# A mixture-of-experts block: from every expert on every token to tiles of tokens sorted by expert

## The diff under test

`moe` is written anew. Each token's expert is found as before; then its rank among the tokens of its expert is computed by two products (`below` counts tokens above it in its tile, `before` those of earlier tiles). GpSimd scatters each normalised row with its token number in a 129th column to the region of its expert in DRAM, by indirect DMA, 32 in all. The tail of each region is filled with rows of zeros whose token numbers lie past the real ones. VectorE builds a table of 40 tiles (`ROUTES` = 32 + 8, the most that 8 rounded-up groups can need, and always all of them): which rows, which expert. For each tile SyncE loads 128 rows at an address from a register; TensorE transposes them, multiplies by `w1` of the expert in a register (the tokens are now the stationary operand, 512 columns move), VectorE adds the bias, TensorE transposes the four blocks back, ScalarE applies the ReLU, TensorE multiplies by `w2`, VectorE adds `b2`, and GpSimd scatters the rows by token number to DRAM. After the last, the results are loaded batch by batch and added to `g.x`. All loops are unrolled. The biases are now loaded to all 128 partitions.

```diff
@@ -1547,239 +1547,383 @@
...
+ROUTES = T + E_
+REGION = B * N + P
+ROW = D + 1
+DEPTH, SLOTS = 4, 8
...
+def moe(nc, g, ins, scratch):
...
+        zT_bank, mid_bank = [pb(f"zT{i}") for i in range(2)], [pb(f"mid{i}") for i in range(2)]
+        midT_bank, y_bank = [pb(f"midT{i}") for i in range(2)], [pb(f"y{i}") for i in range(2)]
+        logits_bank, rank_bank = y_bank
+        w1, w2 = sb("w1", [P, E_, F_]), sb("w2", [P, E_, FT, D])
+        b1, b2 = sb("b1", [P, E_, F_]), sb("b2", [P, E_, D])
+        gate_w, gate_b, col = sb("gate_w", [P, E_]), sb("gate_b", [P, E_]), sb("col", [P, 2])
+        rows = sb("rows", [P, T, ROW])
+        zeros = sb("zeros", [P, 2 * E_, ROW])
...
-        choice, choiceT, choice_all = sb("choice", [P, NT, E_]), sb("choiceT", [E_, N]), sb("choice_all", [P, T, E_])
...
+        choice, before = sb("choice", [P, T, E_]), sb("before", [P, T + 1, E_])
...
+        got = sb("got", [P, SLOTS, ROW])
+        oneT, mid = sb("oneT", [P, 2, P]), sb("mid", [P, 2, F_])
+        midT, y = sb("midT", [P, 2, FT, P]), sb("y", [P, DEPTH, D])
+        back = sb("back", [P, 2, NT, D])
...
         @block.sync
         def _(sp):
...
             sp.dma_start(w1[:, :, :], ins["L0_ffn_w1"].rearrange("e p f -> p e f")).then_inc(experts_in, 16)
             sp.dma_start(w2[:, :, :, :], ins["L0_ffn_w2"].rearrange("e (f p) d -> p e f d", p=P)).then_inc(experts_in, 16)
+            sp.dma_start(b1[:, :, :].rearrange("p e f -> p (e f)"),
+                         ins["L0_ffn_b1"].rearrange("e f -> (e f)").partition_broadcast(P)).then_inc(experts_in, 16)
+            sp.dma_start(b2[:, :, :].rearrange("p e d -> p (e d)"),
+                         ins["L0_ffn_b2"].rearrange("e d -> (e d)").partition_broadcast(P)).then_inc(experts_in, 16)
+            sp.wait_ge(zeros_ready, 2)
+            spare = scratch.sorted[E_ * REGION:E_ * REGION + E_ * P, :].rearrange("(k p) c -> p k c", p=P)
+            sp.dma_start(spare, zeros[:, E_:2 * E_, :]).then_inc(zeroed, 16)
+            sp.wait_ge(tail_ready, 1)
+            for e in range(E_):
+                at = sp.value_load(tails[0:1, e:e + 1], min_val=e * REGION, max_val=e * REGION + B * N)
+                sp.dma_start(scratch.sorted[bass.ds(at, P), :], zeros[:, e, :]).then_inc(zeroed, 16)
+            sp.wait_ge(scattered, 16 * T)
+            sp.wait_ge(zeroed, 16 * (E_ + 1))
+            sp.wait_ge(table_ready, 1)
+            for i in range(ROUTES):
+                if i >= SLOTS:
+                    sp.wait_ge(y_out[i % DEPTH], 16 * ((i - SLOTS) // DEPTH + 1))
+                    sp.wait_ge(oneT_ps.sem, oneT_ps.made(i - SLOTS, 0))
+                at = sp.value_load(table[0:1, 0, i:i + 1], min_val=0, max_val=E_ * REGION + (E_ - 1) * P)
+                sp.dma_start(got[:, i % SLOTS, :], scratch.sorted[bass.ds(at, P), :]).then_inc(got_in[i % SLOTS], 16)
+            for s in range(DEPTH):
+                sp.wait_ge(y_out[s], 16 * (ROUTES // DEPTH))
+            for b in range(B):
+                if b >= 2:
+                    sp.wait_ge(added.sem, added.made(b - 2, 0))
+                sp.dma_start(back[:, b % 2, :, :], scratch.by_token[b * N:(b + 1) * N, :].rearrange("(k p) d -> p k d", p=P)
+                             ).then_inc(back_in[b % 2], 16)
...
         @block.gpsimd
         def _(pool):
...
+            pool.iota(rows[:, :, D:ROW].bitcast(I32).rearrange("p k o -> p (k o)"), pattern=[[P, T]], base=0,
+                      channel_multiplier=1).then_inc(ids_ready, 1)
+            pool.memset(zeros[:, :, :], 0.0).then_inc(zeros_ready, 1)
+            pool.wait_ge(zeros_ready, 1)
+            pool.iota(zeros[:, :, D:ROW].bitcast(I32).rearrange("p k o -> p (k o)"), pattern=[[P, 2 * E_]], base=B * N,
+                      channel_multiplier=1).then_inc(zeros_ready, 1)
...
+            pool.affine_select(out=below[:, :], in_=ones[:, :], compare_op=ALU.is_gt, fill=0.0, base=0, pattern=[[1, P]],
+                               channel_multiplier=-1).then_inc(built, 1)
+            pool.affine_select(out=upto[:, :, :], in_=upto[:, :, :], compare_op=ALU.is_ge, fill=0.0, base=0,
...
+            def scatter(b):
+                pool.wait_ge(dest_ready.sem, dest_ready.made(b, 0))
+                for k in range(b * NT, (b + 1) * NT):
+                    pool.indirect_dma_start(out=scratch.sorted[:, :], out_offset=bass.IndirectOffsetOnAxis(dest[:, k:k + 1], 0),
+                                            in_=rows[:, k, :], in_offset=None).then_inc(scattered, 16)
+            for i in range(B + 2):
+                if i < B:
+                    reciprocal_std(i)
+                if i >= 2:
+                    scatter(i - 2)
+            for b in range(B):
+                pool.tensor_tensor(g.x[:, b * NT:(b + 1) * NT, :], g.x[:, b * NT:(b + 1) * NT, :], g.z[:, b * NT:(b + 1) * NT, :],
+                                   ALU.add).then_inc(summed.sem, 1)
+            for i in range(ROUTES):
+                pool.wait_ge(y_sb.sem, y_sb.made(i, 0))
+                pool.wait_ge(got_in[i % SLOTS], 16 * (i // SLOTS + 1))
+                ids = got[:, i % SLOTS, D:ROW].bitcast(U32)
+                pool.indirect_dma_start(out=scratch.by_token[:, :], out_offset=bass.IndirectOffsetOnAxis(ids, 0),
+                                        in_=y[:, i % DEPTH, :], in_offset=None).then_inc(y_out[i % DEPTH], 16)
...
         @block.vector
         def _(dve):
...
+            def choose(b):
+                at = slice(b * NT, (b + 1) * NT)
+                dve.wait_ge(logits_ps.sem, logits_ps.made(b, 0))
...
+                did(dve.tensor_tensor(choice[:, at, :], logits[:, :, :], bc(best[:, :], E_), ALU.is_equal))
+                settle()
+                for k in range(b * NT, (b + 1) * NT):
+                    last = dve.tensor_tensor(before[:, k + 1, :], before[:, k, :], choice[:, k, :], ALU.add)
+                    if k + 1 < (b + 1) * NT:
+                        did(last)
+                        settle()
+                last.then_inc(chosen.sem, 1)
+            def destine(b):
+                at = slice(b * NT, (b + 1) * NT)
+                dve.wait_ge(rank_ps.sem, rank_ps.made(b, 0))
+                did(dve.tensor_tensor(place[:, :, :], rank_bank[:, 0:NT * E_].rearrange("p (k e) -> p k e", k=NT),
+                                      region[:, :].unsqueeze(1).broadcast_to([P, NT, E_]), ALU.add))
+                settle()
+                did(dve.tensor_tensor(place[:, :, :], place[:, :, :], choice[:, at, :], ALU.mult))
+                settle()
+                did(dve.tensor_reduce(placed[:, :], place[:, :, :], AX, ALU.add))
+                settle()
+                dve.tensor_copy(dest[:, at], placed[:, :]).then_inc(dest_ready.sem, 1)
...
+            def tabulate():
+                dve.wait_ge(counted, 1)
+                did(dve.tensor_copy(count[:, :], logits_bank[:, 0:E_]))
+                settle()
+                dve.tensor_tensor(tails[:, :], count[:, :], region[:, :], ALU.add).then_inc(tail_ready, 1)
+                did(dve.tensor_tensor(over[:, :, :], bc(count[:, :], T), steps[:, :].unsqueeze(1).broadcast_to([P, E_, T]), ALU.is_gt))
...
+            for i in range(B + 2):
+                if i < B:
+                    take_moments(i)
+                if 1 <= i <= B:
+                    affine(i - 1)
+                if i >= 2:
+                    destine(i - 2)
+                if i < B:
+                    normalise(i)
+                if 1 <= i <= B:
+                    choose(i - 1)
+            tabulate()
+            dve.wait_ge(experts_in, 64)
+            for i in range(ROUTES + 2):
+                if i < ROUTES:
+                    dve.wait_ge(oneT_ps.sem, oneT_ps.made(i, 0))
+                    dve.tensor_scalar(oneT[:, i % 2, :], zT_bank[i % 2][:, 0:P], col[:, 0:1], col[:, 1:2], ALU.mult,
+                                      ALU.add).then_inc(oneT_sb.sem, 1)
+                if 1 <= i <= ROUTES:
+                    e = dve.value_load(table[0:1, 1, i - 1:i], min_val=0, max_val=E_ - 1)
+                    dve.wait_ge(mid_ps.sem, mid_ps.made(i - 1, 0))
+                    if i - 1 >= 2:
+                        dve.wait_ge(midT_ps.sem, midT_ps.made(i - 3, 0))
+                    dve.tensor_tensor(mid[:, (i - 1) % 2, :].unsqueeze(1), mid_bank[(i - 1) % 2][:, :].unsqueeze(1), b1[:, bass.ds(e, 1), :],
+                                      ALU.add).then_inc(mid_sb.sem, 1)
+                if i >= 2:
+                    e = dve.value_load(table[0:1, 1, i - 2:i - 1], min_val=0, max_val=E_ - 1)
+                    dve.wait_ge(y_ps.sem, y_ps.made(i - 2, 0))
+                    if i - 2 >= DEPTH:
+                        dve.wait_ge(y_out[(i - 2) % DEPTH], 16 * ((i - 2) // DEPTH))
+                    dve.tensor_tensor(y[:, (i - 2) % DEPTH, :].unsqueeze(1), y_bank[i % 2][:, 0:D].unsqueeze(1), b2[:, bass.ds(e, 1), :],
+                                      ALU.add).then_inc(y_sb.sem, 1)
+            for b in range(B):
```

(186 more changed lines are left out.)

117 lines of the change are left out of this document (35 added, 82 removed).

## The program it belongs to

```python
hn2 = _layernorm(x, ln2_g, ln2_b).reshape(-1, h)          # 4096 tokens x 128
logits = hn2 @ gate_w + gate_b                            # 8 experts
idx = jnp.argmax(logits, axis=-1)
mid = jax.nn.relu(jnp.einsum('th,ehf->etf', hn2, w1) + b1[:, None, :])   # f = 512
y = jnp.einsum('etf,efh->eth', mid, w2) + b2[:, None, :]
moe = y[idx, jnp.arange(hn2.shape[0])]
return x + moe.reshape(b, s, h)
```

## Baseline

| | before |
|---|---|
| median of 3 runs | 3066.42 us (3056.89 to 3066.65) |
| the profiled execution's own time | 3060.84 us |
| its span in the profile | 3059.1 us |
| busy: TensorE (PE) | 2537.9 us, 83% |
| busy: VectorE (DVE) | 1841.3 us, 60% |
| busy: ScalarE (ACT) | 1411.0 us, 46% |
| busy: GpSimd (POOL) | 1129.0 us, 37% |

### Its profile

How to read it: one execution, slowest core, us unless ns; L and a number is a source line. 1 busy time by engine, 2 the same in 40 slices (tenths; PEclk the granted TensorE clock), 3 DMA queues, 4 the chain that set the end, 5 groups by cost and what they waited for, 6 DMA issues and landing times. The chain is left out here.

```text
span 3059.1 us, 49485 instructions
## 1 busy us (share of the span) xinstructions
PE 2537.9 (83%) x14365; PEld 1306.4 (43%) x14365; DVE 1841.3 (60%) x3650; ACT 1411.0 (46%) x2706; POOL 1129.0 (37%) x731
## 2 busy tenths in 40 slices
PE   4516989865588888799999899699999999999962
PEld 2306878752122222477777644133333333333322
DVE  4553353548577776222222166488888888888856
ACT  2301322211276676333333366266666666666640
POOL 4612131324000000000000000288888888888864
PEclk8758999977599999799999999699999999999985
DMA  2332212105211110100000088522222222222200
GB/s 99 138 90 79 73 37 72 36 9 153 76 36 33 37 37 20 56 1 0 0 0 0 29 278 285 147 71 71 71 70 70 70 70 70 70 70 70 70 11 28
DMA packets 232577, 206.83 MB, mean 68 GB/s; under 512 B 57948, under 2 KB 212740, under 8 KB 232212
## 3 DMA queue, kind: packets, MB, share of 16 engines
q1 hardware_dynamic: 224020, 205.07, 22.6%
q10 hardware_dynamic: 8448, 0.53, 0.2%
HBM read 114.79 MB, written 89.39 MB: 67 GB/s over the span
## 5 line engine op out<-in xcount | busy, mean ns | idle before, releaser
L934 DVE TENSOR_REDUCE maxima_l<-max_l 128x1 f32<-128x512 f32 x1024 | 673.8, 685 | 141.8 <-PE max_l L1010 115.8
L974 ACT ACTIVATE probs_l<-exp_l 128x512 f32<-128x512 f32 x1024 | 580.9, 600 | 340.2 <-PE exp_l L1023 328.7
L907 POOL TENSOR_TENSOR part_sums_l<-probs_l 128x1024 f32<-128x1024 f32 x256 | 623.6, 2436 | 183.0 <-ACT probs_l L974 173.5
L1010 PE MATMUL max_l<-k_stack_l,q_stack_l 96*128 96x512 f16 x1024 | 405.5, 396 | 54.6 <-DMA k_stack_l<-scratch_qk_l 25.5
L1023 PE MATMUL exp_l<-q_stack_l,k_stack_l 100*128 100x512 f16 x1024 | 392.1, 385 | 0.0
L1216 DVE TENSOR_REDUCE maxima_l<-max_l 128x2 f32<-128x1024 f32 x256 | 304.6, 1221 | 106.0 <-PE max_l L1300 105.0
L1252 ACT ACTIVATE probs_l<-exp_l 128x512 f32<-128x512 f32 x512 | 282.3, 598 | 140.1 <-PE exp_l L1314 138.5
L1717 ACT ACTIVATE mid_e<-mid_ps_e,b_e 128x512 f32<-128x512 f32 x256 | 175.9, 687 | 295.4 <-PE mid_ps_e L1776 294.9
L1010 PEld LDWEIGHTS max_l<-k_stack_l,q_stack_l 96*128 96x128 f16 x1024 | 99.8, 98 | 440.7 <-DVE maxima_l L934 394.6
L1691 DVE SCALAR_TENSOR_TENSOR x_res<-y_ps_e,choice_all_e,x_res 128x128 f32 (+1 forms) x256 | 72.3, 344 | 353.9 <-PE y_ps_e L1760 353.7
L1058 PE MATMUL pv_bank_l<-probs_l,v_ring_l 128*32 128x512 f32 x2048 | 274.0, 607 | 0.3 <-issue 0.3
(11 more groups left out here) (256 smaller groups left out, 3519.2 us busy)
## 6 DMA issues: line engine op xcount, KB each, us to landing
scratch_qk_l<-parts_g SPq DMA_DIRECT2D x128, 256.0 KB, 2.2
q_stack_l<-scratch_qk_l SPq DMA_DIRECT2D x192, 128.0 KB, 2.7
k_stack_l<-scratch_qk_l SPq DMA_DIRECT2D x192, 128.0 KB, 2.8
scratch_packs<-pack_a SPq DMA_DIRECT2D x32, 640.0 KB, 4.6
pack_b<-scratch_packs SPq DMA_DIRECT2D x32, 640.0 KB, 5.6
scratch_v_l<-v_g SPq DMA_DIRECT2D x32, 512.0 KB, 3.6
v_ring_l<-scratch_v_l SPq DMA_DIRECT2D x64, 256.0 KB, 3.0
scratch_stack_l<-parts_c SPq DMA_DIRECT2D x96, 128.0 KB, 2.3
```

The costliest lines, as they stand in the source:

```text
L907: pool.tensor_tensor(part_sums[:, i, h, :, :], probs[:, i, h, 0:2, :], probs[:, i, h, 2:4, :], ALU.add).then_inc(pair_sum.sem, 1)
L934: dve.reduce_max(maxima[:, s % 2, at % NT, at // NT:at // NT + 1], max_ps[at % 2][:, :], AX).then_inc(max_taken.sem, 1)
L974: act.activation(probs[:, i, at // NT, at % NT, :], exp_ps[exp_bank(s, at)][:, :], ACT.Exp, scale=a.scale).then_inc(prob_tile.sem, 1)
L1010: pe.matmul(max_ps[at % 2][:, :], qs[0:SHIFT_ROW, s % RING, h, k * P:(k + 1) * P], ks[0:SHIFT_ROW, s % RING, h, :], start=True, stop=True) ...
```

## Expected

TensorE was taken to bound the stage, some 494 us with none hidden. Tiles 172, preparation 80, constants and table 20 and reading back 20 sum to 292 us, some 200 us less: 2865 us, range 2825 to 2950.

## Timing with the edit

Faster: a run takes 7.9% less time than it did.

The changed kernel takes 2821.20 us (median of 4 runs, 2817.66 to 2823.08) against 3061.65 us before (4 runs, 3056.16 to 3066.65): the ratio is 0.9214, 95% interval 0.9195 to 0.9234. The profiled execution took 2821.84 us, with a span of 2820.1 us.

The account below looks back on a forecast made before the run.

Parts of the forecast that it names:

- its prices: Expert stage on TensorE: 0.91 us a 512-column product, 0.23 us a 128-column product, 0.165 us a transpose; 2.67 us a tile.
- about 9 us a batch, 80 us with filling: Preparation before the tiles, no longer hidden: small VectorE operations, normalising, GpSimd power and hops to TensorE, summed per batch.
- 1.6 us more, or 4.3 us: Tile loop: TensorE waits for VectorE's order and register loads, added to 2.67 us a tile; times 40, 172 us.
- Constants and table, 20 us: Around the preparation: constants, the table and the end of the scatter add 20 us.
- the way back, 20 us: After the last scatter: reading the results back and adding them adds 20 us.
- The way to the other side, 7 us for an indirect store: Both loops: 72 stores occupy GpSimd 7 us each, 504 us pacing them; kernel about 3136 us; chance of slower 0.04.

## Review

### Why the prediction was right in direction and wrong in size

The prediction was 2865 us, range 2825 to 2950; the kernel took 2821.2 us. The direction held, the sum of the stage was 41 us too high, and the time fell just below the range.

**The main cause of the gain is the number of expert products.** Before, every one of 64 pairs of batch and expert was computed, 473.0 us of TensorE with nothing beside it; after, 40 tiles need 93.6 us of products. That fewer pairs carry the gain was shown on the kernel before: with 2 of its 8 experts computed (their ReLUs and multiply-adds left out with the products of the other six) and nothing sorted, its stage fell from 493.2 to 231.8 us and the kernel took 2793.6 us (one run) instead of 3055.8 us. ReLUs and multiply-adds did not limit the kernel before, whose TensorE was busy in all 410 us of the steady stretch. The prediction said this, and its prices held to about 6%: 0.91, 0.23 and 0.165 us for a wide product, a narrow one and a transpose made 2.67 us a tile, and with register loads and the handover both removed the loop ran at 2.53 us a tile with TensorE busy 99%.

**Where the rest of the gain went.** Products fell by 379 us, the stage by 242. The difference of 137 us is work and waiting that products used to hide or that did not exist: transposes, waits in the tile loop, a preparation that stands alone, and the way back. A tile costs 3.81 us (with the loop run twice the stage grew by 152.3 us for 40 more tiles), twice the 7.39 / 4 = 1.85 us that the old arrangement paid for the same products on 128 tokens. Sorting pays here because it computes 40 such pieces and not 256. Even 40 is one too many, contrary to what the description of the change says: what is added to round eight groups up to whole tiles of 128 is at most 8 x 127 rows and, as 4096 is a multiple of 128, itself a multiple of 128. So it is at most 7 tiles, 39 in all, and the last tile's 3.8 us never serve a token.

**The step that failed: the preparation, "about 9 us a batch, 80 us with filling".** It measured 6.2 us a batch and 54.2 us, 26 of the 41 us. The prediction added the hops to TensorE and the power on GpSimd to VectorE's work. The program works on three batches at a time, so they run beneath it: VectorE was busy 43.2 of 51 us, and waited 1.8 us for the power and 3.1 us for TensorE in the whole preparation. With 0.80 us a batch moved from VectorE to ScalarE the spacing only fell to 6.15 us, and VectorE's wait for GpSimd's power grew from 1.8 to 6.6 us in all. So VectorE and GpSimd are both nearly full, and what one gives up the other keeps: four indirect stores at 1.27 us from one to the next and a power of 1.04 us are 6.1 us a batch.

**The tile loop, "1.6 us more, or 4.3 us".** It measured 156.9 us, 3.9 us a tile with filling, against 172; 15 of the 41 us. The prediction laid 1.6 us a tile on its 2.67 us for two delays, VectorE's order of work and the register loads, with no row behind that figure; both together measured 1.28 us, on 2.53 us. Both were there, but their effects do not add. With the expert numbers as constants in place of register loads on TensorE and VectorE a tile took 3.16 us (stage 27.1 us less, kernel 2783.6 us). With VectorE taking the transposed tile before the older result, and nothing else changed, the stage lost 1.4 us (2818.7 us). Both changes together gave 2.53 us and took 51.1 us off the stage (2766.0 us), more than the two single effects together. They fill the same gap: in the old order the register load runs while VectorE takes the transposed tile, in the new one it stands in the open.

**Constants and table, 20 us, and the way back, 20 us,** measured 4.1 + 16.7 = 20.8 and 19.3 us. That the first figure fits is in part luck. By the trace, not by a run, what fills the 16.7 us is only in part what the prediction named, the table and the end of the scatter: the last store into the regions starts at 1312.7 us, but SyncE is issuing the eight blocks of zeros, each at an address from a register, until 1320.7 us.

**The way to the other side, 7 us for an indirect store,** did not come: 0.96 us of GpSimd, and 2.2 us from issue to landing. The Trainium skill, in "DMA: Bandwidth & Descriptors", section "Anatomy of one DMA — SWDGE (gpsimd) path", has a DMA from GpSimd at about 2.0 us plus the bytes over 436 GB/s; for the 64 KB of one store that is an estimate of 2.15 us, and the trace agrees with its 2.2 us.

**What stays open.** Why the two engines' register loads together cost 0.65 us a tile on the path, rather than one of them alone, was not taken apart: they were removed on TensorE and VectorE at once. Moving the loads earlier in each queue was not tried. Nor was the half clock of the preparation taken apart from the rest, and what fills the 16.7 us before the first tile was read from one trace and changed in no run.

### What to carry to other kernels

When a kernel multiplies everything and masks, count pieces of work times the price of a piece on each side, and then add what the products used to hide; here a piece became twice as dear and the stage still halved, because five in six of them went. In a software pipeline the price of a stretch is its fullest engine, not the sum of the hops; adding them up overstated it by nearly half. Two delays in the same gap may each hide the other, so that removing one alone shows little or nothing (here 1.4 and 27.1 us, against 51.1 us for both): remove both in one run before calling one harmless.

### What the runs showed of the hardware

- Loading one small integer from SBUF into a register and preparing it takes 0.52 us of VectorE's queue (0.30 + 0.19 + 0.02) and 0.47 us of TensorE's (0.30 + 0.15 + 0.02), and none of it counts as busy. The Trainium skill, in "DMA: Bandwidth & Descriptors", section "Latency and other measured facts", puts the floor of such a load at about 600 ns; the trace has 0.30 us for the load itself, and the measurement decides.
- An indirect store of 128 rows of 516 bytes costs GpSimd 0.96 us, and the next starts 0.30 us after it.
- Issuing the load that spreads the 16 KB of biases over 128 partitions held SyncE's queue for 10.74 us; by the trace it delayed nothing here, as the preparation did not need what stood behind it.
- TensorE ran the whole preparation at a granted clock of 0.50, the 1.2 GHz of its two levels of 1.2 and 2.4 GHz: four transposes took 0.66 us just before the stage and 1.16 us as its first work in it, after 8.8 us of idling. In the tile loop the granted clock was 1.00 again. By the trace little was lost by it, since VectorE waited only 3.1 us for TensorE in the preparation.
- Taking work off TensorE can make the rest of it dearer. With 2 of 8 experts in the kernel before, TensorE idled some 4 us before most batches' transposes; the wide products of a pair behind them took 5.20 us, against 3.60 us for a pair in the midst of products, and the granted clock of that stretch was 0.85.
